# ScalarE's turned FFN rows moved ahead of the exponentials of step 7, and GpSimd's scaling cut from two pieces into four

## The chip, the cores and the metric

The kernel runs on one core of a Trainium2 chip. The metric is the time of one execution on the device in microseconds (us), as the median of the runs. One execution was also taken by the hardware profiler; all rows of the trace below are from it.

## What is computed

The reference is a model of two layers on an input of 4 batches x 1024 positions x 128 features. Layer 0 is a retention attention and a mixture of 16 experts; layer 1 is a causal softmax attention with 16 heads of 64 and a feed-forward network (FFN) whose inputs and weights are rounded blockwise to FP4. Only layer 1 matters for the change:

```
att = q k^T / 64 per head, masked to be causal;  p = softmax(att)
y   = p v;  z = W y;  x = x + ga * z
h   = layernorm(x) * (1 + cb) + sb
gate, up = quant(h) wg^T, quant(h) wu^T;  x = x + gb * quant(silu(gate) * up) wd^T
```

All arithmetic of layer 1 is in float32.

## The kernel before

The program is written engine by engine: each engine has its own hand-written order of instructions, and the engines wait for each other on semaphores. A wait stops everything that stands behind it on the same engine.

**Attention of layer 1.** A batch has 8 pairs of heads (`pair(n, p, ...)`), and a pair has 8 steps, one for each tile of 128 query rows. Of step i TensorE (PE) computes the scores of both heads (`scores_of`, L1367). VectorE (DVE) masks them and takes the negated row maximum (`masked_max`, L1779). ScalarE (ACT) takes the exponentials, two instructions in the loop over `hh` (L970). One step later PE transposes the exponentials, first head then second (`turn_probs`, L1405); ACT copies the transposed rows of the first head out of PSUM (`take_turned`, L531) and DVE those of the second (L533). Another step later PE multiplies them with the values (`values_of`, L1383). What is left over of step 7 is done in step 0 and step 1 of the next pair. The six projections of the next pair (L1324, L1327) are spread over steps 0 to 3; ACT and DVE take them (L551, L553).

**FFN tiles among the pairs.** In pairs 1 to 7 of batches 1 to 3, one FFN tile of the batch before is worked on beside the attention: 7 tiles in pairs, 21 in all, and the eighth behind the pairs of the batch. They all use the PSUM bank `FFN_BANK`. DVE quantises the hidden rows in steps 3 to 5 (L465 to L482), PE transposes them at the end of step 6 (`turn_hidden_tile`, L1483), ACT copies them out with two instructions (`take_hidden_tile`, L1029 and L1030), PE multiplies them at the end of step 7 (`down_tile`, L1489), behind the transposes of step 6's second head and ahead of the next pair's scores, and DVE adds the result (`update_tile`, L1873 and L1877). At step 7 ACT's order is: `take_turned` of step 6, two exponentials, `take_hidden_tile`. DVE's order at step 7 is: two `masked_max`, `take_turned`, `quantise_rows_tile` (L472 to L482 on 128 columns), `update_tile`.

**Scaling by GpSimd (POOL).** The softmax denominators of a pair are inverted, transposed, stored to DRAM and read back broadcast by the DMA queue of SyncE (SP) in the next pair. Then GpSimd multiplies the pair's 1024 columns of `yT` with them in place (`scale_values`, L797), in two instructions of 512 columns. Each raises the semaphore `scaled` by one. SP waits on it before it overwrites `scale_y` for the next pair, and PE waits on it before the output projection at the end of the batch (L1517).

**Loops.** Pairs 1 to 6 of a batch are a loop of three rounds of two pairs, written on every engine; batches 1 and 2 are a loop around it, and batch 3 stands outside of that loop.

Of the kernel before, what the change touches and what calls it, by code (L numbers as in the profile page):

```python
# [21 lines left out]
TB = T // P  # L22
NT = B * TB
GT = 4
GW = GT * P
# [15 lines left out]
AP = AH // 2  # L41
# [7 lines left out]
ONE = 1  # L49
# [22 lines left out]
def block_model_kernel(nc, io, out):  # L72
    ctx = ExitStack()
    with ctx:
# [226 lines left out]
        def bank(n):  # L301
            return banks[:, n, :]
# [276 lines left out]
        def _(sp):  # L579
# [95 lines left out]
            def spread_inverses(n):  # L675

                sp.wait_ge(a["inv_sb"], ONE + n + 1)
                sp.dma_start(inv_dram[ds(n, 1)].rearrange("o u q -> (o u) q"), inv_T[0:2 * TB, :]).then_inc(a["bc_out"], 16)
                sp.wait_ge(a["bc_out"], ONE + 16 * n + 16)
                sp.wait_ge(a["scaled"], ONE + 2 * n)  # L680
                for hh in range(2):
                    sp.dma_start(scale_y[hh * AD:(hh + 1) * AD, :].rearrange("v (t q) -> v t q", q=P),
                                 inv_dram[ds(n, 1)].rearrange("o (t h) q -> o h t q", h=2)[:, hh].broadcast_to([AD, TB, P])).then_inc(a["bc"], 16)
# [37 lines left out]
        def _(pool):  # L721
# [68 lines left out]
            def scale_values(b):  # L790

                for p in range(AP):
                    pool.wait_ge(a["bc"], ONE + 32 * (AP * b + p + 1))
                    for half in range(2):
                        cols = slice(half * GW, (half + 1) * GW)
                        pool.wait_ge(a["y"], ONE + 2 * (AP * b + p) + half + 1)
                        pool.tensor_tensor(yT[:, p, cols], yT[:, p, cols], scale_y[:, cols], ALU.mult).then_inc(a["scaled"], 1)  # L797

            def feed_rows(b):
# [31 lines left out]
        def _(act):  # L831
# [119 lines left out]
            def attention_batch(b, first, next_b):  # L951

                def take_y(n, p, half):

                    act.wait_ge(a["pv"], ONE + TB * n + GT * half + GT)
                    apart(act)
                    act.activation(yT[:, ds(p, 1), half * GW:(half + 1) * GW].rearrange("p o t -> p (o t)"), bank(6),  # L957
                                   ACT.Copy).then_inc(a["y"], 1)

                def pair(n, p, parity, prev, next_turn, tile):  # L960
                    for step in range(TB):
                        if step:
                            take_turned(act, n, step - 1, 0, prev)
                        elif prev:
                            take_turned(act, n - 1, TB - 1, 0, True)
                        for hh in range(2):
                            u = 2 * step + hh
                            act.wait_ge(a["max"], ONE + 2 * TB * n + u + 1)
                            row = probs[:, 2 * (step % 2) + hh, 0:(step + 1) * P]
                            act.activation(row, row, ACT.Exp, bias=neg_max[:, u:u + 1], scale=-1.0,  # L970
                                           accum_out=denom[:, parity, u:u + 1]).then_inc(a["exp"], 1)
                        if prev and step == 1:
                            take_y(n - 1, p - 1, 1)
                        if next_turn is not None:
                            for m in AHEAD.get(step, ()):
                                if m in TAKEN_BY_SCALAR:
                                    take_projection(act, n + 1, 1 - parity, m, AHEAD_BANKS[m % 2])
                        if prev and step == 2:
                            take_inverses(n - 1, AHEAD_BANKS[1])
                        if step == GT + 1:  # L980
                            take_y(n, p, 0)
                        if tile is not None and not first:
                            m = TB * (b - 1) + tile
                            if step == 0:
                                take_rows_tile(m)
                            if step == 1:
                                tanh_tile(m)
                            if step == 7:
                                take_hidden_tile(m)
                    if next_turn is None:  # L990
                        take_turned(act, n, TB - 1, 0, True)
                        if next_b is not None:
                            modulate(next_b)
                        take_y(n, p, 1)
                        take_inverses(n, AHEAD_BANKS[0])
                        if next_b is not None:
                            first_pair(next_b)

                def take_inverses(n, frm):

                    act.wait_ge(a["inv_T"], ONE + n + 1)
                    act.wait_ge(a["bc_out"], ONE + 16 * n)
                    act.activation(inv_T[0:2 * TB, :], bank(frm)[0:2 * TB, 0:P], ACT.Copy).then_inc(a["inv_sb"], 1)

                def modulate(b):
                    for g in range(NG):
                        modulate_group(act, a, b, g, 1, 0, 1, NORM_BANKS[g])

                def first_pair(b):
                    for m in TAKEN_BY_SCALAR:  # L1010
                        take_projection(act, AP * b, 0, m, 2 + m)

                if first:
                    modulate(b)
                    first_pair(b)

                def take_rows_tile(m):
                    act.wait_ge(h["rowsT"], ONE + m + 1)
                    act.activation(t_rowsT, bank(FFN_BANK)[:, 0:P], ACT.Copy).then_inc(h["rowsT_sb"], 1)

                def tanh_tile(m):
                    act.wait_ge(h["gate"], ONE + m + 1)
                    act.wait_ge(h["gated"], ONE + m)
                    act.activation(t_tanh, bank(FFN_BANK)[:, 0:FI], ACT.Tanh, scale=0.5).then_inc(h["tanh"], 1)

                def take_hidden_tile(m):
                    act.wait_ge(h["hT"], ONE + m + 1)
                    act.wait_ge(h["out"], ONE + m)
                    act.activation(t_quantT[:, 0:2, :], bank(FFN_BANK)[:, 0:2 * P].rearrange("p (c n) -> p c n", c=2), ACT.Copy).then_inc(h["hT_sb"], 1)  # L1029
                    act.activation(t_quantT[0:FC[2], 2, :], bank(FFN_BANK)[0:FC[2], 2 * P:3 * P], ACT.Copy).then_inc(h["hT_sb"], 1)  # L1030

                act.wait_ge(a["z"], ONE + 2 * b)
                pairs_of_batch(act, b, pair)

                if first:
                    for n, (to, width) in enumerate(((gateT, 3 * P), (upT, 3 * P))):
                        act.wait_ge(f["wT"], ONE + n + 1)
                        act.activation(to, bank(WEIGHT_BANKS[n])[:, 0:width], ACT.Copy).then_inc(f["wT_sb"], 1)
                    act.wait_ge(f["wT"], ONE + 3)
                    down = bank(WEIGHT_BANKS[2])  # L1040
                    act.activation(downT[:, 0:2, :], down[:, 0:2 * P].rearrange("p (c n) -> p c n", c=2), ACT.Copy).then_inc(f["wT_sb"], 1)
                    act.activation(downT[0:FC[2], 2, :], down[0:FC[2], 2 * P:3 * P], ACT.Copy).then_inc(f["wT_sb"], 1)
                else:
                    m = TB * b - 1
                    take_rows_tile(m)
                    tanh_tile(m)
                    take_hidden_tile(m)
# [33 lines left out]
        def _(pe):  # L1081
# [234 lines left out]
            def attention_batch(b, first, next_b):  # L1316
# [185 lines left out]
                if not first:  # L1502
                    m = TB * b - 1
# [3 lines left out]
                for p in range(AP):  # L1507
                    if not first:
                        if p == 1:
                            gate_tile(m)  # L1510
                        if p == 2:
                            up_tile(m)
                        if p == 6:
                            turn_hidden_tile(m)
                        if p == 7:
                            down_tile(m)
                    pe.wait_ge(a["scaled"], ONE + 2 * AP * b + 2 * p + 2)  # L1517
                    for t in range(TB):
                        last = pe.matmul(bank(t // GT)[:, t % GT * P:(t % GT + 1) * P], yT[:, p, t * P:(t + 1) * P], w_z[:, p, :],  # L1519
                                         start=(p == 0 and t % GT == 0), stop=(p == AP - 1), skip_group_check=True)  # L1520
                        if p == AP - 1 and t % GT == GT - 1:
                            last.then_inc(a["z"], 1)
# [509 lines left out]
```

## Time and profile before

| | |
|---|---|
| median of 3 runs | 2122.55 us (2120.17 to 2123.64) |
| profiled execution, whole time | 2124.31 us |
| its span, first to last instruction | 2122.5 us |
| PE busy | 1843.8 us, 87% |
| DVE busy | 1299.2 us, 61% |
| ACT busy | 1067.7 us, 50% |
| POOL busy | 279.2 us, 13% |

Matmuls are pipelined and their ends are modelled, so a busy PE is not a PE at its peak. In the rows below a time in brackets is the time for which the engine was idle before the instruction, and the name behind the arrow is what it waited for last. Of a row that merges several instructions (x2, x8) the duration runs from the first start to the last end. An operation's shape is partitions x elements.

### The profile page before, as it was taken

The numbers are of one execution on the slowest core, as the hardware profiler recorded it, in microseconds if no ns is written. First come the engines' busy times: TensorE is split into PE (matmuls) and PEld (weight loads), VectorE is DVE, ScalarE is ACT, GpSimd is POOL, SyncE is SP. The second block draws the span as 40 slices with busy tenths as digits, with TensorE's granted clock in tenths as the row PEclk, the third lists the DMA queues.
The fourth block names the chain that finished last, engine by engine and source line by source line (L and its number), as shares of the span: only waits on it lengthen the run. The fifth ranks groups of instructions, "written<-read, shape, count | busy, mean of one in ns | idle before, by whom it ended". The sixth has DMA issues, their size and how long they took to land.

```text
span 2122.5 us, 42127 instructions
## 1 busy us (share of the span) xinstructions
PE 1843.8 (87%) x13137; PEld 1108.8 (52%) x13137; DVE 1299.2 (61%) x3135; ACT 1067.7 (50%) x2212; POOL 279.2 (13%) x283
## 2 busy tenths in 40 slices
PE   6888732999999899999999998899999899999954
PEld 3555521222222466667666666666666665666643
DVE  5777697234343556566677667476676556766756
ACT  2333211788887456564555555255555445555511
POOL 3444432000000000000200000200000020000020
PEclk9999865899999899999999999999999999999977
DMA  3000079789894110001010010100100101000000
GB/s 108 1 0 0 12 118 158 97 106 112 101 113 45 32 23 20 22 19 29 2 29 15 14 28 15 26 15 15 28 14 14 25 15 27 17 14 20 22 21 10
DMA packets 79139, 79.68 MB, mean 38 GB/s; under 512 B 5929, under 2 KB 59693, under 8 KB 78878
## 3 DMA queue, kind: packets, MB, share of 16 engines
q1 hardware_dynamic: 79005, 78.09, 23.1%
q8 instruction: 62, 1.02, 0.2%
q14 instruction: 72, 0.58, 0.1%
HBM read 70.06 MB, written 7.60 MB: 37 GB/s over the span
## 4 chain that ended last, share of the span: by engine, by line
PE 68%; issue 13%; DVE 8%; ACT 5%; DMA 2%; POOL 2%; SPq 1%; DVEq 1%; ACTq 0%; POOLq 0%; PEldq 0%
PE banks L1367 15%; PE banks L1405 13%; PE banks L1383 12%; PE banks L1324 5%; PE banks L1234 5%; PE banks L1243 5%; PE banks L1327 3%; PE banks L1519 3%; ACT arena L970 2%; ACT arena L930 2%; DMA parts_dram<-arena 2%; PE banks L1266 1%; DVE arena L553 1%; PE banks L1489 1%; PE banks L1478 1%
## 5 line engine op out<-in xcount | busy, mean ns | idle before, releaser
L1779 DVE CUSTOM_DVE_ANT_0 arena<-banks,mod_rows 128x640 f32<-128x640 f32 (+7 forms) x512 | 369.7, 755 | 210.0 <-PE banks L1367 164.3
L970 ACT ACTIVATE arena<-arena 128x640 f32<-128x640 f32 (+7 forms) x512 | 392.4, 769 | 94.9 <-DVE arena L1779 91.7
L1367 PE MATMUL banks<-arena 64*128 64x512 f32 (+3 forms) x1536 | 345.2, 519 | 45.5 <-DVE arena L553 24.3
L1405 PE MATMUL banks<-const,arena 128*128 128x128 f32 x2304 | 363.8, 285 | 2.0 <-ACT arena L970 0.9
L531 ACT ACTIVATE arena<-banks 128x512 f32<-128x512 f32 (+3 forms) x384 | 174.5, 489 | 368.4 <-PE banks L1405 368.3
L1405 PEld LDWEIGHTS banks<-const,arena 128*128 128x128 f32 x2304 | 246.1, 141 | 158.9 <-issue 137.1
L1383 PE MATMUL banks<-arena 128*64 128x128 f32 x4608 | 308.1, 278 | 2.6 <-DVE arena L533 2.0
L930 ACT ACTIVATE arena<-banks 128x1024 f32<-128x1024 f32 x256 | 248.2, 1021 | 54.8 <-PE banks L1234 51.5
L533 DVE COPY arena<-banks 128x512 f32<-128x512 f32 (+3 forms) x384 | 202.0, 554 | 117.9 <-PE banks L1405 115.2
L1383 PEld LDWEIGHTS banks<-arena 128*64 128x64 f32 x4608 | 246.6, 136 | 44.6 <-issue 42.1
L1367 PEld LDWEIGHTS banks<-arena 64*128 64x128 f32 x1536 | 155.5, 186 | 182.5 <-issue 131.1
L797 POOL TENSOR_TENSOR arena<-arena,mod_rows 128x512 f32<-128x512 f32 x64 | 81.6, 1298 | 1160.1 <-DMA mod_rows<-inv_dram 1160.1
L1735 DVE SCALAR_TENSOR_TENSOR arena<-banks,const,arena 128x512 f32 (+1 forms) x128 | 95.8, 751 | 202.9 <-PE banks L1243 200.6
L1234 PE MATMUL banks<-arena 99*128 (+1 forms) x512 | 146.2, 389 | 6.5 <-PEq L1224 2.1
L1243 PE MATMUL banks<-arena 128*32 128x512 f32 x1024 | 137.6, 609 | 0.5 <-ACT arena L930 0.5
L1324 PE MATMUL banks<-arena 128*128 128x512 f32 x256 | 128.3, 628 | 3.6 <-ACT arena L957 1.8
L553 DVE COPY arena<-banks 128x512 f32<-128x512 f32 x96 | 66.3, 690 | 90.6 <-PE banks L1324 79.1
L1234 PEld LDWEIGHTS banks<-arena 99*128 99x128 bf16 x512 | 34.1, 98 | 152.2 <-ACT arena L930 79.9
L970 ACT ACTIVATION_READ_ACCUMULATOR arena<-arena 128x1 f32 x512 | 97.2, 190 | 0.0
L551 ACT ACTIVATE arena<-banks 128x512 f32<-128x512 f32 x96 | 56.6, 589 | 60.6 <-PE banks L1324 55.6
L1324 PEld LDWEIGHTS banks<-arena 128*128 128x128 f32 x256 | 47.7, 206 | 40.8 <-issue 38.5
L1205 PE MATMUL banks<-const,arena 128*128 128x128 f32 x32 | 8.6, 434 | 68.5 <-POOL arena L447 68.5
(189 smaller groups left out, 2028.6 us busy)
## 6 DMA issues: line engine op xcount, KB each, us to landing
arena<-wT_dram SPq DMA_DIRECT2D x128, 256.0 KB, 18.2
mod_rows<-inv_dram SPq DMA_DIRECT2D x64, 256.0 KB, 4.2
arena<-in_qkv SPq DMA_DIRECT2D x34, 192.0 KB, 4.0
arena<-parts_dram SPq DMA_DIRECT2D x48, 128.0 KB, 5.6
parts_dram<-arena SPq DMA_DIRECT2D x8, 384.0 KB, 9.0
x<-in_x SPq DMA_DIRECT2D x4, 512.0 KB, 8.7
wT_dram<-arena SPq DMA_DIRECT2D x8, 256.0 KB, 5.1
arena<-in_r_const SPq DMA_DIRECT2D x1, 1536.0 KB, 6.6
```

Of the source, the lines that this page charges most:

```text
L531: eng.activation(to, frm, ACT.Copy).then_inc(a["t0_sb"], 1)
L533: eng.tensor_copy(to, frm).then_inc(a["t1_sb"], 1)
L930: act.activation(hidden[:, u, :], banks[:, 2 * (u % 2):2 * (u % 2) + 2, :].rearrange("p n t -> p (n t)"), ACT.Gelu).then_inc(e["gelu"], 1)
L970: act.activation(row, row, ACT.Exp, bias=neg_max[:, u:u + 1], scale=-1.0, accum_out=denom[:, parity, u:u + 1]).then_inc(a["exp"], 1)
L1234: last = pe.matmul(bank(2 * (u % 2) + n), w1_stack[0:KST, pair * P:(pair + 1) * P], stack_flat[0:KST, ds(cj, 1), :].rearrange("k o t -> k ...
L1243: last = pe.matmul(bank(4 + half)[32 * n:32 * n + 32, :], w2_pairs[:, 4 * half + n, :], hidden[:, 2 * half + n // 2, n % 2 * GW:(n % 2 + 1 ...
L1324: last = pe.matmul(bank(to), w_qkv[:, parity, which, :], hT[:, g, :], start=True, stop=True)
L1367: last = pe.matmul(bank(2 * hh + at // GW)[:, 0:w], q_pair[head, parity, i * P:(i + 1) * P], k_pair[head, parity, at:at + w], start=True, ...
L1383: last = pe.matmul(bank(6)[hh * AD:(hh + 1) * AD, i % GT * P:(i % GT + 1) * P], v_pair[:, parity, kk, hh * AD:(hh + 1) * AD], probsT[:, 2 ...
L1405: last = pe.transpose(bank(turn_bank(i, hh, q))[:, kk % GT * P:(kk % GT + 1) * P], probs[:, 2 * (i % 2) + hh, kk * P:(kk + 1) * P], ident)
L1735: dve.scalar_tensor_tensor(out=slot, in0=bank(4 + half), scalar=cst("b2")[:, half:half + 1], in1=slot, op0=ALU.add, op1=ALU.mult).then_inc ...
L1779: dve.tensor_tensor_reduce(out=probs[:, 2 * (step % 2) + hh, 0:w], in0=banks[:, 2 * hh:2 * hh + 2, :].rearrange("p n t -> p (n t)")[:, 0:w ...
```

## The change

At step 7, ACT now runs `take_hidden_tile` behind `take_turned` and ahead of the two exponentials, where it ran behind them. GpSimd scales a pair's 1024 columns in four instructions of 256 columns, where it used two of 512; the wait for the half of `yT` stands in front of the first and third. The counts that SP and PE wait for on `scaled` become 4 a pair. Nothing else differs.

```diff
-                sp.wait_ge(a["scaled"], ONE + 2 * n)
+                sp.wait_ge(a["scaled"], ONE + 4 * n)
...
-                    for half in range(2):
-                        cols = slice(half * GW, (half + 1) * GW)
-                        pool.wait_ge(a["y"], ONE + 2 * (AP * b + p) + half + 1)
+                    for part in range(4):
+                        cols = slice(part * GW // 2, (part + 1) * GW // 2)
+                        if part % 2 == 0:
+                            pool.wait_ge(a["y"], ONE + 2 * (AP * b + p) + part // 2 + 1)
                         pool.tensor_tensor(yT[:, p, cols], yT[:, p, cols], scale_y[:, cols], ALU.mult).then_inc(a["scaled"], 1)
...
+                        if tile is not None and not first and step == 7:
+                            take_hidden_tile(TB * (b - 1) + tile)
                         for hh in range(2):
                             u = 2 * step + hh
                             act.wait_ge(a["max"], ONE + 2 * TB * n + u + 1)
...
                             if step == 1:
                                 tanh_tile(m)
-                            if step == 7:
-                                take_hidden_tile(m)
...
-                    pe.wait_ge(a["scaled"], ONE + 2 * AP * b + 2 * p + 2)
+                    pe.wait_ge(a["scaled"], ONE + 4 * AP * b + 4 * p + 4)
```

## Rows read from the trace of the kernel before

**Rows 1.** The page, part 4: shares of the chain that ended last, by engine.

```profile
PE 68%; issue 13%; DVE 8%; ACT 5%; DMA 2%; POOL 2%; SPq 1%; DVEq 1%; ACTq 0%; POOLq 0%; PEldq 0%
```

**Rows 2.** Groups by line: count | busy us, mean ns | idle us before.

```profile
L1489 PE MATMUL banks<-arena 128*128 128x128 f32 x144 | 22.1, 290 | 23.6 <-ACT arena L1030 23.6
```

**Rows 3.** Timeline, ACT, step 7 of a pair: start us, us, instruction.

```profile
1512.06 0.98 ACT L531 ACTIVATE arena<-banks 128x512 f32<-128x512 f32 x2 [1.62 <-PE banks L1405]
1512.93 1.15 ACT L970 ACTIVATE arena<-arena 128x1024 f32<-128x1024 f32 x1
...
1515.19 0.38 ACT L1029 ACTIVATE arena<-banks 128x256 f32<-128x256 f32 x1
1515.46 0.27 ACT L1030 ACTIVATE arena<-banks 96x128 f32<-96x128 f32 x1
1517.84 1.08 ACT L531 ACTIVATE arena<-banks 128x512 f32<-128x512 f32 x2 [2.11 <-PE banks L1405]
```

**Rows 4.** Timeline, PE, the same stretch.

```profile
1508.94 0.49 PE L1483 MATMUL banks<-const,arena 128*128 128x128 f32 x3
...
1513.67 0.98 PE L1405 MATMUL banks<-const,arena 128*128 128x128 f32 x7
1515.78 0.93 PE L1489 MATMUL banks<-arena 128*128 128x128 f32 x6 [1.13 <-ACT arena L1030]
...
1517.06 1.09 PE L1405 MATMUL banks<-const,arena 128*128 128x128 f32 x8
...
1523.51 1.97 PE L1383 MATMUL banks<-arena 128*64 128x128 f32 x32
```

**Rows 5.** Timeline, DVE, the same stretch.

```profile
1517.77 0.29 DVE L1873 TENSOR_TENSOR arena<-banks,mod_rows 128x128 f32<-128x128 f32 x1 [0.38 <-DVE arena L482]
...
1519.01 0.29 DVE L1779 CUSTOM_DVE_ANT_0 arena<-banks,mod_rows 128x128 f32<-128x128 f32 x1
...
1520.55 1.29 DVE L533 COPY arena<-banks 128x512 f32<-128x512 f32 x2 [1.24 <-PE banks L1405]
```

**Rows 6.** Timeline, DVE, end of the next pair: the loop's turn, batch 2.

```profile
1562.42 0.29 DVE L1779 CUSTOM_DVE_ANT_0 arena<-banks,mod_rows 128x128 f32<-128x128 f32 x1 [3.36 <-PE banks L1405]
...
1563.08 1.29 DVE L533 COPY arena<-banks 128x512 f32<-128x512 f32 x2
```

**Rows 7.** DMA queues, 1557 to 1564 us: packets, MB, share of 16 engines.

```profile
q14 instruction: 2, 0.02, 0.7%
```

**Rows 8.** Timeline, PE, the same turn.

```profile
1564.51 1.97 PE L1383 MATMUL banks<-arena 128*64 128x128 f32 x32 [0.32 <-DVE arena L533]
```

**Rows 9.** Timeline, DVE, a turn of batch 3's loop.

```profile
1825.47 0.29 DVE L1779 CUSTOM_DVE_ANT_0 arena<-banks,mod_rows 128x128 f32<-128x128 f32 x1 [0.52 <-issue]
```

**Rows 10.** Timeline, POOL: the scaling of two pairs.

```profile
1538.88 2.51 POOL L797 TENSOR_TENSOR arena<-arena,mod_rows 128x512 f32<-128x512 f32 x2 [37.80 <-DMA mod_rows<-inv_dram]
1765.39 2.79 POOL L797 TENSOR_TENSOR arena<-arena,mod_rows 128x512 f32<-128x512 f32 x2 [39.44 <-DMA mod_rows<-inv_dram]
```

**Rows 11.** Timeline, DVE, beside these two.

```profile
1540.42 1.35 DVE L472 SCALAR_TENSOR_TENSOR arena<-arena 128x352 f32<-128x352 f32 x1
...
1542.18 0.34 DVE L475 TENSOR_SCALAR arena<-arena 128x352 f32<-128x352 f32 x1
...
1765.97 1.08 DVE L472 SCALAR_TENSOR_TENSOR arena<-arena 128x352 f32<-128x352 f32 x1
1767.08 1.30 DVE L474 TENSOR_SCALAR arena<-arena 128x352 uint32<-128x352 uint32 x1
1768.41 0.34 DVE L475 TENSOR_SCALAR arena<-arena 128x352 f32<-128x352 f32 x1
```

**Rows 12.** Timeline, PE, step 6 of the first of them.

```profile
1543.91 2.65 PE L1367 MATMUL banks<-arena 64*128 64x512 f32 x8 [0.31 <-DVE arena L1779]
```

**Rows 13.** POOL by line: count, ns min/median/max, first and last start, shape.

```profile
L797 POOL TENSOR_TENSOR arena<-arena,mod_rows x64: 1266/1278/1654, 762.8 to 2036.7; 128x512 f32<-128x512 f32 x64
L774 POOL TENSOR_TENSOR arena<-arena x32: 719/728/787, 63.8 to 243.5; 128x256 f32<-128x256 f32 x32
```

## The prediction

> **What bounds the kernel now.** The shares of the chain that ended last come first: PE has 68% of it, GpSimd 2% [rows 1]. So a part of this change counts only where it ends a wait of PE. The groups by line then say for what PE waits. In front of `down_tile` it idles 23.6 us, all of it for ACT's second copy L1030 [rows 2]: 21 waits, one in each pair that carries an FFN tile, 1.13 us each but for one of 1.05. The timelines of one such step 7 show why. PE ends its transposes at 1513.67 + 0.98 = 1514.65 and starts `down_tile` only at 1515.78 [rows 4], because ACT runs two exponentials of about 1.13 us each before the two copies, which end at 1515.46 + 0.27 = 1515.73 [rows 3]. The data of the copies was there long before: `turn_hidden_tile` ended at 1508.94 + 0.49 = 1509.43 [rows 4].
>
> **Part 1, the copies ahead of the exponentials.** Nothing is added or removed. ACT would take the hidden rows when `take_turned` ends at 1512.06 + 0.98 = 1513.04 [rows 3]. The new wait stands in front of the exponentials, but its data is 3.6 us old by then. The copies hold ACT for 1515.73 - 1515.19 = 0.54 us, so they end near 1513.6, about 1.1 us before PE asks. The stall goes, and PE runs on 1.13 us earlier. What is late next?
> - The exponentials end 0.45 to 0.54 us later, the first near 1514.6, the second near 1515.8. PE needs the first for the transposes of row tile 7, which start at 1517.06 [rows 4] and would start at 1515.93: slack 1.3 us. ACT's next copy stood behind 2.11 us of idle time [rows 3]; of that 2.11 - 1.13 = 1.0 us is left.
> - DVE's order is untouched. `update_tile` waited for DVE's own chain and not for `down_tile` (0.38 behind L482 [rows 5]), so DVE does not get earlier. It is free at about 1519.30, behind L1779 of 1519.01, and its copy L533 at 1520.55 idled 1.24 for PE [rows 5]. With PE 1.13 earlier 0.1 us of this is left: it just holds, and L533's reader on PE, L1383 at 1523.51 [rows 4], has another 1.7 us. In the three pairs whose next pair is the last of its batch the idle time is 1.14 or more against 1.12.
> - **The loop's turn is different.** At the end of the second pair of a round DVE idles 3.36 us before L1779 [rows 6], while PE's scores for it are long done. The DMA queues show two instruction packets in just that stretch [rows 7]: DVE is waiting for its own code. There are four such turns (two in batch 1, two in batch 2; 3.05 to 3.36 us); in batch 3 the same turn costs 0.52 [rows 9]. After the four, DVE's copies run from 1563.08 to 1564.37 [rows 6] and PE already waits for them at 1564.51, here 0.32 us [rows 8], at the others 0.1 or less. DVE's path from PE's transposes to there does not pass through `down_tile`, so PE will only wait 1.12 us longer: these four give nothing.
>
> The Trainium skill, Runtime: NRT & Kernel Launch, section Instruction fetch mechanics, says that a taken branch to a page no longer held must fetch it before execution goes on. The packets agree; by that rule the gap hangs on the branch and not on PE, which speaks against the second rival below.
>
> Sum of part 1: 23.6 - 4 x 1.12 = 19.1 us.
>
> **Part 2, four pieces of 256 columns.** GpSimd is off the chain, but beside it DVE's L472 to L475 (hidden rows, two inputs in SBUF) take longer: L472 takes 1.35 where it takes 0.52 alone, and ends at 1541.77, that is 0.38 after GpSimd's end at 1541.39 [rows 10, 11]. In all pairs where it was issued during a piece it ends 0.38 after that piece. PE then waits for the next L1779, 0.31 here [rows 12]. DVE's masks and PSUM copies keep their durations beside GpSimd.
>
> A 256-column operation of the same kind takes 0.728, one of 512 takes 1.278 [rows 13]; two of 512 in a row take 2.51, so they overlap by 0.045. Four of 256 are then an estimated 4 x 0.728 - 3 x 0.045 = 2.78 us: 0.27 more of GpSimd, which idles 38 us ahead of the next [rows 10]. At the end of a batch PE reaches the last pair's product over 5 us behind the scaling, so the longer time is hidden there.
>
> What happens between pieces is shown by the second pair: L472, issued 0.58 after GpSimd's start, gets in between the two pieces, ends 0.38 after the first, and the second ends at 1768.18, 1.13 later, 0.15 less than it takes alone. Then L474 waits for that one: 1.30 instead of 0.34, ending 0.20 after it [rows 10, 11]. DVE was let in between in all three pairs that had the occasion.
>
> With this, count from GpSimd's start:
> - 14 of 19 pairs issue L472 1.45 to 1.82 us in (1.54 here). Before, L475 ends at 1542.52, or 3.64 in. After, L472 falls in the third piece, which ends at 2.10; L472 ends at 2.48; the fourth piece ends at 2.48 + 0.73 - 0.15 = 3.06; L474, now held by it, ends at 3.26 and L475 at 3.63. **Nothing gained**: the one long wait becomes two short ones. 14 x -0.01 = -0.1.
> - Two pairs issue it at 1.31 and 1.33, close to the second piece's end at 1.41: 0 or -0.37 each, taken as -0.4 together.
> - Two pairs issue it at 0.10 and 0.58. Before, L475 ends 3.36 in [rows 10, 11]; after, L472, L474 and L475 each get in behind one piece and L475 ends at 2.65: -0.7 each, and PE's wait behind it, about 1.0, can take that. -1.4. One pair at 1.21: -0.1.
> - In the last pairs of batches 1 and 2 four short normalisations (L327) stand there: one more piece to wait for, +0.1 each.
>
> Sum of part 2: -1.8 us. Bounds: **+6.3** if GpSimd never lets DVE in (0.27 in 16 pairs, 0.5 in the three early ones, 0.5 for L327), **-5.4** if DVE, once let in, is not held again (0.43 in each pair, no more than PE's wait there, plus the early ones). I take the value between, since three rows show both the letting in and the second hold.
>
> The Trainium skill, SBUF: State Buffer, section Who interferes with whom, calls the shared port pair an exclusive lock for a whole instruction, taken also by one-input DVE operations in a two-port mode. The rows of L472 and L474 agree. It does not say who comes next when both wait: with GpSimd first the sum is +6.3, with DVE first -1.8.
>
> **Total.** The profiled execution took 2124.3 us (span 2122.5), 1.8 over the median of 2122.55. 2124.3 - 19.1 - 1.8 = 2103.4; taken from the median, **2101.6 us**.
>
> **The rivals.**
> - GpSimd keeps DVE out over all four pieces: 2122.55 - 19.1 + 6.3 = 2109.8. For it: pieces follow each other with overlap. Against: three rows.
> - The loop's turns give back too (the gap shrinks when PE is early): 2101.6 - 4.5 = 2097.1. Against: the code packets.
> - The pieces free DVE for good: 2122.55 - 19.1 - 5.4 = 2098.0. Against: L474's 1.30.
> - No change: PE only moves its wait to the next point, as at the loop's turns, in all 21 pairs. DVE's slack is 1.24 against 1.13 and could be eaten by something small; then part 2 alone is left, 2120.8.
> - Slower: the exponentials of step 7 are what PE waits for next. They lie on ACT behind the copies in all 21 pairs; if PE's transposes of row tile 7 come to wait for them, each pair costs the 0.45 us by which they are later: 2122.55 + 9.5 = 2132. It decides once the slack of 1.3 us above is gone, for example if ACT reaches the copies late or they wait for L1483.
>
> **How the numbers follow.** Chances: forecast 0.61, GpSimd first 0.12, turns give back 0.07, freed for good 0.08, no change 0.08, slower 0.04. The forecast's own spread is about 2099 to 2105. The range takes in the first four cases, 0.88: from 2097 to 2110. A change of 0.2%, 4.2 us, is about what a measurement of this kernel can tell from none. The first four cases are faster by more (0.88); no change is within it (0.08); slower 0.04.
>
> **What would show it.** Right: `down_tile` with no idle time before it in 21 pairs; L1030 ahead of L970; at four turns PE's wait before L1367 or L1383 for DVE grown to about 1.1 to 1.5 us; pairs 39.2 us apart instead of 40.3, those with a turn unchanged; L472 shorter and L474 longer; four pieces in 2.8 us when alone, 3.1 with one DVE operation between. Wrong: a wait of PE at L1405 for ACT's L970 at the start of a pair, pieces without a gap beside an L472 that ends after the fourth, or DVE's L533 at step 0 with no idle time and PE waiting for it.

## The result

The changed kernel takes **2095.8 us** (median of 4 runs, 2094.9 to 2097.0) beside 2121.4 us of the kernel before (4 runs): ratio 0.9876, 95% interval 0.9864 to 0.9888, that is 25.6 us less. The forecast was 2101.6 us with a range of 2097 to 2110, a gain of 20.9: the sign was right, the gain is 4.6 us larger, and the time lies 1.2 us below the range (the median of before is 1.2 us lower than the one the forecast started from).

In the lines of after, a line of before from L797 on stands one to three lines lower (L1405 is L1406, L1489 is L1490, L970 is L973); L465 to L553 keep their numbers. Each experiment shifts the later lines likewise by what it adds.

Page, part 4, shares of the chain that ended last; it answers to [rows 1].

```profile
PE 70%; issue 12%; DVE 9%; ACT 3%; POOL 2%; DMA 2%; DVEq 1%; SPq 1%; ACTq 0%; POOLq 0%; PEldq 0%
```

ACT's share fell from 5% to 3%; DVE's rose from 8% to 9%. Groups by line of after (count | busy us, mean ns | idle us before), to be held against [rows 2]:

```profile
L1490 PE MATMUL banks<-arena 128*128 128x128 f32 x144 | 20.0, 275 | 0.0
```

The 23.6 us of idle time are gone, and the matmuls themselves are shorter by 2.1 us. Timeline of PE in after, step 7 of a pair of batch 3 (start us, us, instruction), against [rows 4]:

```profile
1802.44 0.98 PE L1406 MATMUL banks<-const,arena 128*128 128x128 f32 x7
1803.26 0.83 PE L1490 MATMUL banks<-arena 128*128 128x128 f32 x6
1804.03 0.49 PE L1368 MATMUL banks<-arena 64*128 64x128 f32 x4
```

Timeline of ACT in after, the same stretch, against [rows 3]:

```profile
1800.84 0.98 ACT L531 ACTIVATE arena<-banks 128x512 f32<-128x512 f32 x2 [1.62 <-PE banks L1406]
1801.70 0.39 ACT L1030 ACTIVATE arena<-banks 128x256 f32<-128x256 f32 x1
1801.97 0.28 ACT L1031 ACTIVATE arena<-banks 96x128 f32<-96x128 f32 x1
1802.12 1.16 ACT L973 ACTIVATE arena<-arena 128x1024 f32<-128x1024 f32 x1
...
1805.23 1.09 ACT L531 ACTIVATE arena<-banks 128x512 f32<-128x512 f32 x2 [0.73 <-PE banks L1406]
```

The copies end at 1801.97 + 0.28 = 1802.25, 1.0 us before PE starts `down_tile` at 1803.26. From PE's transposes to `down_tile` it is now 0.82 us, start to start; in [rows 4] it was 1515.78 - 1513.67 = 2.11. ACT's next copy has 0.73 us of idle time left of 2.11: it is asked for 1.38 us earlier, not 1.13.

DVE's copy of step 0 had 1.24 us of idle time in [rows 5]. In a pair of batch 2 without a loop turn it has none left, and PE still does not wait for it. Timelines of DVE and PE in after:

```profile
1508.38 1.29 DVE L533 COPY arena<-banks 128x512 f32<-128x512 f32 x2
...
1511.25 1.97 PE L1384 MATMUL banks<-arena 128*64 128x128 f32 x32
```

At the start of the last pair of batches 1 and 2 PE waits for it longer than before (0.14 us there), here in batch 1:

```profile
1284.46 1.97 PE L1384 MATMUL banks<-arena 128*64 128x128 f32 x32 [0.35 <-DVE arena L533]
```

Where the time went, in the two profiled executions: the distance between two pairs is read from the start of ACT's copy in `take_inverses` (L1003; L1004 in after), of which there is one in each pair. Batch 0, which carries no FFN tile, is the same in both (35.35, 35.30). From the first copy of batch 1 to the last one of batch 3 it is 968.6 us before and 943.8 after:

| pairs with an FFN tile | before | after | gain, all of them |
|---|---|---|---|
| 11 whole pairs, mean | 40.28 | 38.86 | 15.6 |
| 6 short ones at the ends of batches | 36.8 and 33.4 on average | 35.2 and 32.0 | 8.9 |
| 4 with a loop turn | 40.99, 40.75, 40.66, 41.01 | 40.84, 40.75, 40.38, 42.22 | -0.8 |
| two changes of batch | 151.5 together | 150.4 | 1.1 |

The profiled executions differ by 2124.3 - 2097.0 = 27.3 us; 2.3 of them lie ahead of layer 1, where the kernels are the same (its first `take_inverses` at 755.72 and 753.45; over all the profiles shown here it lies between 752.5 and 758.7).

The last of the turn pairs lost about 1.5 us (42.22 against 40.66, the mean of the other three), most of it to TensorE's clock. Windows of after (the column behind POOL's is the granted clock):

```profile
1550.00:1552.00 2.00, 1.52 (x8) 0.90 (x10) 1.90 (x8) 1.79 (x7) 0.00 (x0) 1.00 0.00 0
1552.00:1554.00 2.00, 2.00 (x28) 2.00 (x28) 1.11 (x5) 1.09 (x4) 0.00 (x0) 0.66 0.01 4
1554.00:1556.00 2.00, 2.00 (x11) 1.15 (x8) 0.29 (x1) 0.60 (x1) 0.00 (x0) 0.50 0.00 0
1556.00:1558.00 2.00, 2.00 (x8) 0.79 (x6) 0.54 (x1) 0.60 (x1) 0.00 (x0) 0.98 0.00 0
```

It falls from 1.00 (2.4 GHz) to 0.50 (1.2 GHz) behind two waits at the turn, shown by the timeline of PE in after:

```profile
1550.12 1.10 PE L1368 MATMUL banks<-arena 64*128 64x256 f32 x4 [0.75 <-DVE arena L1780]
...
1551.86 2.96 PE L1384 MATMUL banks<-arena 128*64 128x128 f32 x32 [0.36 <-DVE arena L533]
```

The 32 matmuls of L1384 take 2.96 us here, 1.97 in [rows 8]. And this is what PE's earlier start came to at the turns: it waits 0.75 + 0.36 us for DVE (0.61 to 0.63 + 0.36 at the other three), because DVE waits for its own code as it did in [rows 6]. The timeline of DVE in after, the same turn:

```profile
1549.77 0.29 DVE L1780 CUSTOM_DVE_ANT_0 arena<-banks,mod_rows 128x128 f32<-128x128 f32 x1 [3.22 <-issue]
```

GpSimd and DVE in one of the forecast's 14 pairs, against [rows 10, 11]. The timeline of POOL in after:

```profile
1487.71 3.07 POOL L798 TENSOR_TENSOR arena<-arena,mod_rows 128x256 f32<-128x256 f32 x4 [37.73 <-DMA mod_rows<-inv_dram]
```

and that of DVE:

```profile
1489.20 0.99 DVE L472 SCALAR_TENSOR_TENSOR arena<-arena 128x352 f32<-128x352 f32 x1
1490.23 0.75 DVE L474 TENSOR_SCALAR arena<-arena 128x352 uint32<-128x352 uint32 x1
1491.02 0.34 DVE L475 TENSOR_SCALAR arena<-arena 128x352 f32<-128x352 f32 x1
```

From GpSimd's start L472 ends at 2.48, the pieces at 3.07, L474 at 3.27 and L475 at 3.65; the forecast said 2.48, 3.06, 3.26 and 3.63.

### The profile page after: what moved, and what is told of

The parts are those of the page before. It is cut to its first block, busy times and chain, and to the rows that moved or that the text cites. A ratio compares the mean times of both kernels' runs of the same rounds, so it can differ in the third digit from the quotient of the medians.

```text
span 2095.2 us, 42191 instructions
## 1 busy us (share of the span) xinstructions
PE 1838.8 (88%) x13137; PEld 1109.9 (53%) x13137; DVE 1295.7 (62%) x3135; ACT 1067.1 (51%) x2212; POOL 293.6 (14%) x347
## 4 chain that ended last, share of the span: by engine, by line
PE 70%; issue 12%; DVE 9%; ACT 3%; POOL 2%; DMA 2%; DVEq 1%; SPq 1%; ACTq 0%; POOLq 0%; PEldq 0%
PE banks L1368 15%; PE banks L1406 14%; PE banks L1384 13%; PE banks L1235 5%; PE banks L1325 5%; PE banks L1244 5%; PE banks L1328 3%; PE banks L1520 3%; ACT arena L931 2%; DMA parts_dram<-arena 1%; PE banks L1267 1%; DVE arena L553 1%; PE banks L1479 1%; POOL arena L774 1%; DVE arena L533 1%
## 5 line engine op out<-in xcount | busy, mean ns | idle before, releaser
L973 ACT ACTIVATE arena<-arena 128x640 f32<-128x640 f32 (+7 forms) x512 | 392.4, 770 | 118.3 <-DVE arena L1780 115.9
L1406 PE MATMUL banks<-const,arena 128*128 128x128 f32 x2304 | 363.7, 285 | 2.0 <-ACT arena L973 0.9
L1406 PEld LDWEIGHTS banks<-const,arena 128*128 128x128 f32 x2304 | 245.9, 141 | 159.3 <-issue 136.4
L1384 PE MATMUL banks<-arena 128*64 128x128 f32 x4608 | 309.1, 279 | 4.0 <-DVE arena L533 3.8
L1384 PEld LDWEIGHTS banks<-arena 128*64 128x64 f32 x4608 | 247.5, 137 | 45.9 <-issue 43.5
L533 DVE COPY arena<-banks 128x512 f32<-128x512 f32 (+3 forms) x384 | 202.0, 554 | 98.8 <-PE banks L1406 95.9
L798 POOL TENSOR_TENSOR arena<-arena,mod_rows 128x256 f32<-128x256 f32 x128 | 96.0, 782 | 1125.6 <-DMA mod_rows<-inv_dram 1125.6
L553 DVE COPY arena<-banks 128x512 f32<-128x512 f32 x96 | 66.2, 690 | 87.8 <-PE banks L1325 76.3
L973 ACT ACTIVATION_READ_ACCUMULATOR arena<-arena 128x1 f32 x512 | 97.2, 190 | 0.0
```

Of the source, the lines that this page charges most:

```text
L533: eng.tensor_copy(to, frm).then_inc(a["t1_sb"], 1)
L1384: last = pe.matmul(bank(6)[hh * AD:(hh + 1) * AD, i % GT * P:(i % GT + 1) * P], v_pair[:, parity, kk, hh * AD:(hh + 1) * AD], probsT[:, 2 ...
L1406: last = pe.transpose(bank(turn_bank(i, hh, q))[:, kk % GT * P:(kk % GT + 1) * P], probs[:, 2 * (i % 2) + hh, kk * P:(kk + 1) * P], ident)
```

## The experiments

Three things were to be settled. **What a wait of PE in front of `down_tile` costs**: theory B says what its bracket in the rows shows, 1.13 us; theory S says the shift of the start of the work behind it, 1.3 us or more. **What the loop's turns are** (theory T: DVE's own code, so that PE's gain is lost there). **What part 2 does**: nothing, or something only on top of part 1. "Plain pairs" are the 11 whole pairs without a turn.

**Each part alone.** Part 1 is the moved copies with two pieces, part 2 the four pieces with the copies behind the exponentials.

```diff
+                        if tile is not None and not first and step == 7:
+                            take_hidden_tile(TB * (b - 1) + tile)
...
-                            if step == 7:
-                                take_hidden_tile(m)
```

> Part 1 alone: the copies of the turned hidden rows ahead of the exponentials, GpSimd still in two pieces. Theory S (a stall is worth the distance between two starts, not the time in brackets): every one of the 17 pairs without a loop turn gives back 1.29 us in front of down_tile and 0.08 in a down_tile that no longer starts cold, about 1.30 of it kept, so 22 us, and the four turns 0 to 0.3 each: 22 to 23 us under the kernel before, pairs of batch 3 without GpSimd trouble 1.30 shorter. Theory B (as in the prediction, the bracket of 1.13 is the worth, and part 2 brought the rest): 19 us under, pairs 1.13 shorter.

> Part 2 alone: GpSimd in four pieces, the copies still behind the exponentials. Theory S: what is left of the whole effect, 2 to 3 us under the kernel before, made by the few pairs in which VectorE meets GpSimd early in its work; L472 shorter and L474 longer everywhere. Theory B: about 6 us under, since part 1 brings only 19.

Part 1: 2101.9 us (5 runs) beside 2122.5 of before, ratio 0.9912 (0.9897 to 0.9927); plain pairs 38.97 in a profile that again has one turn pair of 42.3. Part 2: 2122.8 us (11 runs), ratio 0.9998 (0.9989 to 1.0007), plain pairs 40.24: by itself it is worth -0.4 us, between -2.3 and +1.5. Of part 1 S expected 22 to 23 us and B 19: the medians give 20.7 and the ratio 15.5 to 21.9, between the two, while the plain pairs are 1.31 us shorter than in the first profile of before (S 1.30, B 1.13). Of part 2 S expected a gain of 2 to 3 us and B of 6: B's is ruled out, S's barely fits.

**The three kernels again**, without an edit, the last two beside one set of runs of before (2121.98).

> The kernel before once more, for its profile: the trace of the changed kernel reaches layer 1's attention 2.3 us earlier than that of the kernel before, where no instruction differs. If that is the spread of single executions, this one lies anywhere within 3 us of the two in the time to the first scores of layer 1, and its pairs have the same periods as the kernel before within 0.1 us.

> The changed kernel once more, beside part 1 alone in the same call, to settle whether part 2 does anything on top of part 1. Theory S: 24 to 26 us under the kernel before; pairs as in the first trace of the changed kernel within 0.2 us, except at the four loop turns, where a pair takes 40.4 to 40.9 us, or about 1.4 us more where TensorE's granted clock falls to half behind the wait. Rival: part 2 does nothing, then the same time as part 1 alone within 1 us.

> Part 1 alone once more. Theory S: 21 to 23 us under the kernel before and 2 to 3 us over the changed kernel; the spread of its runs (2098 to 2106 the first time) comes from turns at which the granted clock falls. Rival: the same as the changed kernel within 1 us.

Before: 2122.4 us, plain pairs 40.35. After: 2098.3 (4 runs), 0.9886 (0.9871 to 0.9901), plain pairs 38.87. Part 1: 2100.0 (4 runs), 0.9891 (0.9876 to 0.9906), plain pairs 38.86. So the whole change is worth 24 to 26 us, and part 2 on top of part 1 is 1.7 us here, which these intervals do not tell from nothing. The changed kernel again had one turn pair of 42.4, part 1 one of 42.9.

**The copies between the two exponentials** (two pieces).

```diff
                         for hh in range(2):
                             u = 2 * step + hh
+                            if tile is not None and not first and step == 7 and hh == 1:
+                                take_hidden_tile(TB * (b - 1) + tile)
...
-                            if step == 7:
-                                take_hidden_tile(m)
```

> Part 1 with the copies between the two exponentials of step 7, GpSimd in two pieces. The copies then end at about the modelled end of TensorE's transposes, so the trace shows next to no idle time in brackets (0 to 0.1 us) in front of down_tile. Theory S: a wait without brackets still costs the overlap of two neighbouring matmul groups (0.16) and a cold start (0.08), so the pairs are about 0.2 us longer than with the copies in front, and the kernel 3 to 4 us slower than part 1 alone. Theory B: brackets gone, so the same time as part 1 alone within 1 us.

2102.4 us (4 runs), ratio 0.9908 (0.9893 to 0.9923). Timeline of PE:

```profile
1804.78 0.98 PE L1405 MATMUL banks<-const,arena 128*128 128x128 f32 x7
1805.77 0.94 PE L1489 MATMUL banks<-arena 128*128 128x128 f32 x6
```

There is no idle time before `down_tile`, as in after; yet it starts 0.99 us behind the transposes instead of 0.82 and takes 0.94 instead of 0.83, and plain pairs are 39.13 us apart, 0.15 to 0.27 more than with the copies in front. That is for S, a wait that the row does not show and that has a price, but with the scatter of the pairs not sharply. The time speaks for neither: 2102.4 beside 2101.9 us of part 1, where S expected 3 to 4 us and B none, but part 1's runs scatter from 2098 to 2106. The last three experiments settle it.

**VectorE's loop of pairs written out**, on that engine alone (`unrolled_on` holds no other), in the changed kernel.

```diff
+            if eng is unrolled_on.get("dve"):
+                for i in range(AP // 2 - 1):
+                    pair(AP * b + 2 * i + 1, 2 * i + 1, 1, True, i + 1, 2 * i)
+                    pair(AP * b + 2 * i + 2, 2 * i + 2, 0, True, i + 1, 2 * i + 1)
+                pair(AP * b + AP - 1, AP - 1, 1, True, None, AP - 2)
+                return
```

> The changed kernel with the loop of pairs written out on VectorE alone (three rounds in a row in each batch), so that VectorE has no branch at the four turns. Theory T (at the turns VectorE waits for its own code, and TensorE for VectorE): the idle time of 3.2 us in front of L1780 goes, the turn pairs fall from 40.4 to 40.8 us to the 38.6 to 39 of their neighbours, no clock falls there, and the kernel is 7 to 9 us under the changed kernel. Rival: the code is too long to be held either way, the straight code has to be loaded as well, and VectorE waits at other places for as long: within 2 us of the changed kernel.

2088.2 us (5 runs), ratio 0.9840 (0.9827 to 0.9854), some 8 to 10 us below after. Timeline of DVE at the turn that had the 3.22 us:

```profile
1546.74 0.29 DVE L1887 TENSOR_TENSOR x<-x,arena 128x128 f32 x1 [0.24 <-DVE arena L1883]
1547.10 0.29 DVE L1789 CUSTOM_DVE_ANT_0 arena<-banks,mod_rows 128x128 f32<-128x128 f32 x1
```

The mask follows at once. The four turn pairs are 38.98, 38.93, 38.89 and 39.09 us long, as long as plain ones (38.85): T holds. Beside them the changed kernel's turn pairs in its two profiles, those at the low clock left out, are 1.5 to 2.1 us longer (40.38 to 40.98).

**GpSimd's scaling held back** until DVE has finished L475 of the same pair, in the changed kernel (`first` is true for batch 0, which carries no FFN tile).

```diff
+                    if not first and p < AP - 1:
+                        pool.wait_ge(h["hidden_step"], ONE + HIDDEN_STEPS * (TB * (b - 1) + p) + 7)
```

> The changed kernel with GpSimd's scaling held back until VectorE has done the last of the three operations of step 4 that meet it (L475 of the hidden rows), in the 21 pairs with an FFN tile. Theory P (the waits of TensorE in front of step 6's scores are GpSimd's work): L472 takes 0.52, L474 0.34 and L475 0.34 in all of them, the waits of 0.2 to 0.9 us in front of L1368 at step 6 go, and the kernel is 4 to 5 us under the changed kernel. Rival: the scaling only meets the three operations of step 5 (L480 to L482) instead, and the time stays within 1 us.

2080.7 us (5 runs), ratio 0.9807 (0.9794 to 0.9821): 15 to 17.5 us below after, three times what was expected (4 to 5) or more. GpSimd and DVE now take turns. Timeline of POOL:

```profile
1854.59 2.79 POOL L800 TENSOR_TENSOR arena<-arena,mod_rows 128x256 f32<-128x256 f32 x4 [35.29 <-DVE arena L475]
```

and of DVE, ahead of it:

```profile
1853.14 0.52 DVE L472 SCALAR_TENSOR_TENSOR arena<-arena 128x352 f32<-128x352 f32 x1
1853.69 0.34 DVE L474 TENSOR_SCALAR arena<-arena 128x352 uint32<-128x352 uint32 x1
1854.07 0.34 DVE L475 TENSOR_SCALAR arena<-arena 128x352 f32<-128x352 f32 x1
```

Every plain pair is 38.07 to 38.11 us long, where in after they lay between 38.59 and 39.26. PE's scores of step 6 show where the 0.78 us were. The timeline of PE in after:

```profile
1868.97 0.77 PE L1406 MATMUL banks<-const,arena 128*128 128x128 f32 x5
1869.97 2.65 PE L1368 MATMUL banks<-arena 64*128 64x512 f32 x8 [0.24 <-DVE arena L1780]
```

and the same step with the scaling held back:

```profile
1855.56 0.77 PE L1408 MATMUL banks<-const,arena 128*128 128x128 f32 x5
1856.25 2.19 PE L1370 MATMUL banks<-arena 64*128 64x512 f32 x8
```

The scores start 0.69 us behind the transposes instead of 1.00, and the eight matmuls take 2.19 us instead of 2.65: 0.31 + 0.46 = 0.77. The row of eight has a wait inside it, for DVE's mask of the second head, whose scores start 0.88 us behind the first head's in after and 0.42 with the scaling held; the bracket shows only the wait ahead of the first.

**Both at once**: VectorE's loop written out and the scaling held back.

> The changed kernel with two further edits together: VectorE's loop of pairs written out, and GpSimd's scaling held until VectorE has finished the hidden rows (L475) of the same pair. If the two losses are independent (the four loop turns each cost 1.8 to 2.0 us; the meeting of GpSimd and VectorE costs 0.78 us a pair), every pair with two projections' pairs is 38.1 us apart, those with a turn too (38.0 to 38.2), and the time is that of the kernel with the held scaling alone less 4 x 1.85 = 7.4 us: 2073 us (2070 to 2076). If they are two names of one loss (both make VectorE late in front of the next scores), the gains do not add: turn pairs stay near 38.9 as in the written-out kernel alone, and the time is 2077 to 2081 us.

**2072.4 us** (5 runs), ratio 0.9761 (0.9748 to 0.9775), the fastest of all. Plain pairs are 38.06 to 38.09 in batches 1 and 2, the turn pairs 38.08, 38.43, 38.07 and 38.43. The two losses are independent: 8.4 us below the held scaling alone (7.4 expected; batch 3's loop gained 0.2 us a pair besides). The two of 38.43 miss the expected 38.0 to 38.2: in them DVE idles 0.71 us instead of 0.36 ahead of a mask of step 5, away from the turn, and why stays open.

**The price of the wait, without the scatter.** With the scaling held back all pairs of a kernel agree within 0.1 us, so the three places of the copies were compared once more, with two pieces: behind the exponentials (the kernel before), in front (part 1), between. The edits are those shown.

> The kernel before (copies behind the exponentials, two pieces of 512 columns) with GpSimd's scaling held until VectorE has finished the hidden rows of the same pair. It takes the meeting of GpSimd and VectorE away, so the pair shows the worth of part 1 by itself. Theory S (a wait of TensorE in front of down_tile costs the shift of its start, 1.30 us, of which the bracket shows 1.13): plain pairs 38.08 + 1.30 = 39.38 us apart. Theory B (it costs what the bracket shows): 38.08 + 1.13 = 39.21. The time under S about 2122 - 20 x 0.85 = 2105 us (2102 to 2108); if the meeting costs nothing while the stall in front of down_tile is there (VectorE has that slack), it stays at 2117 to 2122 and the pairs near 40.2.

> Part 1 alone (copies ahead of the exponentials, two pieces of 512 columns) with GpSimd's scaling held until VectorE has finished the hidden rows of the same pair. If the number of pieces matters only through the meeting with VectorE, the plain pairs are 38.08 us apart as with four pieces held, and the time is that of the latter within 2 us: 2079 to 2083 us. If shorter pieces are worth something by themselves (or cost their 0.27 us more), the pairs differ from 38.08 by 0.1 us or more and the time by over 2 us.

> The copies between the two exponentials of step 7, two pieces of 512 columns, GpSimd's scaling held until VectorE has finished the hidden rows. With the copies there, TensorE reaches down_tile about when they end, so the profile gives it no idle time before it, but its start is later than with the copies in front. Theory S (the start counts, not the bracket): plain pairs 38.08 + 0.15 to 0.25 = 38.23 to 38.33 us apart, down_tile 0.93 us long, 2083 to 2086 us. Theory B (no bracket, no cost): 38.08 as with the copies in front, 2079 to 2083 us.

| copies | us | ratio | plain pairs | turn pairs |
|---|---|---|---|---|
| behind | 2104.1 | 0.9910 (0.9894 to 0.9925) | 39.45 to 39.48 | 40.15, 39.92, 39.96, 39.88 |
| between | 2086.9 | 0.9829 (0.9814 to 0.9844) | 38.33 to 38.38 | 40.05, 40.00, 39.91, 39.90 |
| in front | 2081.7 | 0.9807 (0.9792 to 0.9822) | 38.06 to 38.10 | 39.97, 39.89, 39.99, 39.98 |

Moving the copies is worth **1.39 us** in each plain pair and nothing at the turns, 2104.1 - 2081.7 = 22.4 us in all. S expected 39.38 for the first row and B 39.21; it is 39.47. S expected 38.23 to 38.33 for the second (2083 to 2086 us) and B 38.08; it is 38.35. B falls. S is a little short in both rows, since besides the later start `down_tile` itself takes 0.10 us longer behind a wait: 1.29 + 0.10 = 1.39, and 0.16 + 0.10 = 0.26. Four pieces in place of two (2080.7 against 2081.7, both 0.9807 of before) make no difference once GpSimd and DVE do not meet.

The trace does hold a price close to it, in the rows of the weight loads (PEld). Groups by line, copies behind:

```profile
L1491 PE MATMUL banks<-arena 128*128 128x128 f32 x144 | 22.1, 290 | 23.6 <-ACT arena L1032 23.6
L1491 PEld LDWEIGHTS banks<-arena 128*128 128x128 f32 x144 | 17.9, 190 | 28.5 <-ACT arena L1032 28.5
```

and copies between:

```profile
L1491 PE MATMUL banks<-arena 128*128 128x128 f32 x144 | 22.1, 290 | 0.0
L1491 PEld LDWEIGHTS banks<-arena 128*128 128x128 f32 x144 | 17.9, 190 | 4.8 <-ACT arena L1032 4.8
```

28.5 / 21 = 1.36 us and 4.8 / 21 = 0.23 us a pair, beside 1.39 and 0.27 measured; the matmul rows say 1.12 and 0. The last load before the wait ends 0.23 us ahead of the modelled end of the last matmul. The kernel before had the same row all along:

```profile
L1489 PEld LDWEIGHTS banks<-arena 128*128 128x128 f32 x144 | 17.9, 190 | 28.5 <-ACT arena L1030 28.5
```

## Why the prediction was right, and where it was wrong

- **The stall of 21 pairs goes**: right. No idle time is left before `down_tile`, L1031 runs ahead of L973, and no other wait of PE took its place in the 11 plain pairs.
- **What a pair gains**: the step that failed. "23.6 - 4 x 1.12 = 19.1" took the idle time in front of the matmuls for the worth of the wait. That idle time is counted from the modelled end of the matmuls before; without the wait the next matmuls start 0.16 us ahead of that end (1803.26 against 1802.44 + 0.98 = 1803.42), and the six of `down_tile` take 0.83 instead of 0.93, as in the three tiles of before that wait for nothing. So the term was mis-sized: a plain pair gains 1.39 us where 1.13 was put. In the kernels with held scaling the 11 plain pairs bring 15.3 us and the six short ones 7.4 (1.15 to 1.39 each), together 22.7 against the 19.1 forecast; their medians put the whole part at 22.4.
- **DVE's slack, "it just holds"**: it did not, for the same reason. With PE 1.39 us earlier, L533 of step 0 has 0 to 0.06 us of idle time left in the plain pairs. There the slack ahead of L1384 takes the rest, as the forecast had it. At the start of the last pair of batches 1 and 2, where 1.14 stood against 1.12, PE's wait for L533 grows from 0.14 to 0.35 us, and the two pairs around it gain 1.15 instead of 1.39 in the held kernels.
- **The exponentials end later, with slack**: right. ACT's next copy kept 0.73 us (1.0 forecast, less by the same 0.26 us), and PE does not wait for L973 at the start of a pair. The slower rival was far off.
- **The four turns give nothing**: right. PE's waits there grew to about 1.0 to 1.1 us, on two instructions in place of one, and the held kernels give the turn pairs the same length with the copies behind and in front. Writing out VectorE's loop shows that its branch is the cause. The Trainium skill, Runtime: NRT & Kernel Launch, section Instruction fetch mechanics, lets a taken branch to code that is no longer held stop an engine until it is fetched. The traces agree: without the branch the 3.22 us are gone. Not foreseen: in one turn pair the clock fell to half behind these waits, and the pair is about 1.5 us longer.
- **Part 2**: the mechanism was right to 0.02 us (DVE gets in between pieces, and the next piece holds L474), and so was "nothing gained": of the 19 pairs in which the two meet, 15 end L475 at 3.64 to 3.66, three at 3.37 to 3.44, and the one that issues L472 early at 2.68 (2.65 forecast). -1.8 us cannot be told from the -0.4 measured alone (-2.3 to +1.5), nor from the 1.7 us on top of part 1. No rival took place: L474 was held, and L472 was let in. The Trainium skill, SBUF — State Buffer, section Who interferes with whom, gives the port pair that DVE and GpSimd share to one of them for a whole instruction, while the other is blocked. L472, L474 and L475 at 0.52, 0.34 and 0.34 us with GpSimd held back, beside 0.99, 0.75 and 0.34 where they meet, agree.
- **The bound of -5.4 for part 2 was wrong**, though it did not come into play. "0.43 in each pair, no more than PE's wait there" read the bracket again: the eight matmuls of [rows 12] take 2.65 us, 2.19 without the meeting. What GpSimd and DVE lose by meeting is 0.8 us a pair (40.28 against 39.47 with the copies behind, 38.86 against 38.08 with them in front), 15 to 18 us in all. The same misreading made the expectation for the held scaling a third of what it brought or less.

In sum: -19.1 - 1.8 from 2122.55 was forecast. Part 1 is worth 22.4 us where nothing else disturbs the pairs, and with the forecast's own -1.8 for part 2 that is 24.2; the two comparisons of the changed kernel gave 25.6 and 23.7. So most of the miss is the 3.3 us by which part 1 was undersized. The second median of the changed kernel, 2098.3 us, lies inside the range of 2097 to 2110: on which side of 2097 a measurement falls is chance, but both intervals put the gain above the 20.9 forecast (23.8 to 28.9 and 21.0 to 27.4). What stays open is a few us of part 2 on top of part 1: part 1 with GpSimd unheld gave 20.7 and 22.0, each with one turn pair at the lower clock in its profile, 1.7 us less than the whole change in the one comparison that had both kernels, and 5 in the ones that had not. Alone, and with the scaling held back, the four pieces are worth nothing that can be told.

## What to carry to other kernels

Price a wait of TensorE by the shift of the start of the work behind it, or by the idle time of the weight loads (within 0.04 us in the two cases here), not by the bracket of the matmuls; and compare the length of a merged row with the same row where nothing waits, since a wait inside it need not show a bracket. Where two engines block each other, moving the one with time to spare by a few microseconds can be worth more than making its pieces smaller. A gain ahead of a loop's turn is lost if another engine waits there for its own code, and writing the loop out on that engine alone was enough here.

## What the runs showed of the hardware that was not expected

- The meeting of GpSimd and VectorE lets L475 end 0.9 us later (2.16 us behind L472's start against 1.27), and nearly all of it comes out at the end of the pair (0.78 to 0.89 us over the profiles with and without the meeting), with two pieces as with four.
- A loop's turn on VectorE, behind a body of two pairs, costs that engine 3.05 to 3.36 us; in the kernels with the copies in front and the scaling held the turn pairs are 1.8 to 2.0 us longer than plain ones, with the copies behind 0.4 to 0.7. With the loop written out on VectorE alone the mask behind the four turns follows with 0.06 us of idle time.
- The granted clock fell to 0.50 (1.2 GHz) for some 3 us behind waits of 0.75 and 0.36 us at one turn of the changed kernel; at three like turns with 0.61 to 0.63 and 0.36 us it did not. It happened in the three other profiles with the copies in front and GpSimd unheld, at that turn or another, and in none where the turn or the meeting was taken away. The length of the waits does not decide it: behind 0.90 and 0.36 us in the second profile of the changed kernel it stayed at 1.00. What does stays open.
